# Moving the second query job ahead of four adapter products, and finishing the last projection one half at a time

### What does this kernel compute?

```python
xn = layernorm(x)                                   # x: (2, 1024, 512)
q, k, v = split(clip(xn @ w_qkv.T, -8, 8))          # 512 wide each
q, k = layernorm(q) * w + b, layernorm(k) * w + b   # then 32 heads of 16
scores = q @ k.T / 4 + slope[h] * (key - query)     # causal
s = (softmax(scores) @ v) @ w_out.T
h = einsum('bsd,nrd->nbsr', xn, lora_A)             # 8 adapters of rank 16
lora = einsum('nbsr,nor->bso', h, lora_B * coef)
g = silu(xn @ W.T + bias + lora)
out = x + s * g
```

### What does the change do?

TensorE's list takes Q1 ahead of W0 to W3 instead of behind them. VectorE's list is ordered to match: f1 and the later steps of Q0 are moved around, and taking Q1 and its statistics come ahead of and between the takings of the W products. ScalarE computes Q1's deviation (sQ1) behind z0. As Q1 has a lower number among the jobs, the waits of SyncE and GpSimd for "Q1 is out" are over earlier. In the last chunk of the projection TensorE does all matmuls of the first half of the rows and then those of the second; VectorE alone multiplies and adds, half by half, and GpSimd's add is gone.

```diff
-STAGE1 = ("... T00 V2 X7 T01 W0 W1 W2 W3 Q1 K4 T10 K5 T11 K6 K7 V3 V4 T20 V5 T21 "
+STAGE1 = ("... T00 V2 X7 T01 Q1 W0 W1 W2 W3 K4 T10 K5 T11 K6 K7 V3 V4 T20 V5 T21 "
...
-VECTOR1: "... l0 eQ0 gQ0 f0 c6 f1 GQ0 RQ0 nQ0 eV2 c7 f2 f3 eW0 eW1 eW2 eW3 eQ1 gQ1 GQ1 RQ1 nQ1 eK4 ..."
+VECTOR1: "... l0 eQ0 f0 f1 gQ0 c6 GQ0 eV2 c7 RQ0 nQ0 f2 f3 eQ1 gQ1 eW0 GQ1 eW1 RQ1 nQ1 eW2 eW3 eK4 ..."
...
-SCALAR1: "... sQ0 h7 t2 t3 z0 z1 z2 z3 sQ1 t4 t5 ..."
+SCALAR1: "... sQ0 h7 t2 t3 z0 sQ1 z1 z2 z3 t4 t5 ..."
...
-                pool.wait_ge(res_in, 16)
-                pool.wait_ge(y_gated, 1)
-                pool.tensor_tensor(y[:, 0, :], y[:, 0, :], x_res[:, 0, :], ALU.add).then_inc(y_done[0], 1)
...
                     pe.wait_ge(a_hi, c + 1)
-                    for u in tiles:
+                    low_of = 1 if c == DC - 1 else len(tiles)
+                    for i, u in enumerate(tiles):
                         for w in range(2):
                             pe.matmul(out_bank[u], aT[:, 0, c, u * P:(u + 1) * P], wo_split[:, w, c, :], start=(c == 0 and w == 0), stop=False)
-
-                    pe.wait_ge(ring_done, RING_JOBS.index(("channels", c, 0)) + 1)
-                    for u in tiles:
-                        mm = pe.matmul(out_bank[u], aT[:, 1, c, u * P:(u + 1) * P], wo_split[:, 0, c, :], start=False, stop=(c == DC - 1))
-                        if c == DC - 1:
-                            mm.then_inc(projected, 1)
+                        if i + 1 < low_of:
+                            continue
+
+                        pe.wait_ge(ring_done, RING_JOBS.index(("channels", c, 0)) + 1)
+                        for x in tiles if c < DC - 1 else (u,):
+                            mm = pe.matmul(out_bank[x], aT[:, 1, c, x * P:(x + 1) * P], wo_split[:, 0, c, :], start=False, stop=(c == DC - 1))
+                            if c == DC - 1:
+                                mm.then_inc(projected, 1)
...
                 for u in range(QT):
                     v.wait_ge(projected, u + 1)
                     v.tensor_tensor(y[:, u, :], out_bank[u], gate[:, u, :], ALU.mult).then_inc(y_gated, 1)
-
-                v.wait_ge(y_gated, QT)
-                v.tensor_tensor(y[:, QT - 1, :], y[:, QT - 1, :], x_res[:, QT - 1, :], ALU.add).then_inc(y_done[QT - 1], 1)
+                    v.wait_ge(y_gated, u + 1)
+                    v.tensor_tensor(y[:, u, :], y[:, u, :], x_res[:, u, :], ALU.add).then_inc(y_done[u], 1)
```

More of the change, by code:

```diff
@@ L91 @@
 QUADS = PAIRS // 2
-STAGE1 = ("X0 X1 K0 X2 K1 X3 K2 X4 K3 V0 X5 V1 Q0 X6 T00 V2 X7 T01 W0 W1 W2 W3 Q1 K4 T10 K5 T11 K6 K7 V3 V4 T20 V5 T21 "
+STAGE1 = ("X0 X1 K0 X2 K1 X3 K2 X4 K3 V0 X5 V1 Q0 X6 T00 V2 X7 T01 Q1 W0 W1 W2 W3 K4 T10 K5 T11 K6 K7 V3 V4 T20 V5 T21 "
           "V6 Z0 M0 M1 M2 M3 M4 Z1 V7").split()
@@ L104 @@
 VECTOR1 = ("a0 A0 r0 b0 a1 A1 w0 r1 b1 c0 w1 c1 a2 A2 a3 A3 r2 b2 eK0 r3 b3 gK0 GK0 c2 a4 A4 RK0 nK0 r4 b4 c3 eK1 gK1 a5 GK1 A5 eK2 RK1 nK1 c4 "
-           "gK2 r5 b5 GK2 a6 A6 eK3 RK2 nK2 c5 gK3 r6 b6 GK3 eV0 a7 RK3 nK3 A7 eV1 r7 b7 l0 eQ0 gQ0 "
-           "f0 c6 f1 GQ0 RQ0 nQ0 eV2 c7 f2 f3 eW0 eW1 eW2 eW3 eQ1 gQ1 GQ1 RQ1 nQ1 eK4 gK4 f4 GK4 f5 RK4 nK4 eK5 gK5 f6 GK5 f7 RK5 nK5 "
+           "gK2 r5 b5 GK2 a6 A6 eK3 RK2 nK2 c5 gK3 r6 b6 GK3 eV0 a7 RK3 nK3 A7 eV1 r7 b7 l0 eQ0 "
+           "f0 f1 gQ0 c6 GQ0 eV2 c7 RQ0 nQ0 f2 f3 eQ1 gQ1 eW0 GQ1 eW1 RQ1 nQ1 eW2 eW3 eK4 gK4 f4 GK4 f5 RK4 nK4 eK5 gK5 f6 GK5 f7 RK5 nK5 "
            "eK6 gK6 GK6 RK6 nK6 eK7 gK7 GK7 RK7 nK7 eV3 eV4 f8 f9 eV5 f10 f11 eV6 eZ0 M0 M1 M2 M3 M4 eZ1 eV7").split()
 SCALAR1 = ("x0 k0 x1 k1 h0 k2 k3 h1 x2 x3 v0 v1 sK0 h2 x4 h3 v2 v3 sK1 q0 x5 q1 h4 sK2 q2 q3 x6 h5 sK3 x7 h6 t0 t1 sQ0 h7 t2 t3 "
-           "z0 z1 z2 z3 sQ1 t4 t5 sK4 t6 t7 sK5 sK6 sK7 t8 t9 t10 t11").split()
+           "z0 sQ1 z1 z2 z3 t4 t5 sK4 t6 t7 sK5 sK6 sK7 t8 t9 t10 t11").split()
 WEIGHTS = "kvqz"
```

### What did one profiled run look like?

One profiled execution on the slowest core, in us unless ns is written; L12 is line 12 of the kernel. 1 busy time (PEld: TensorE's weight loads), 2 busy tenths in 40 slices (PEclk: granted clock), 3 DMA queues, 4 the chain that ended last, 5 costly groups with the idle time before them and its releaser, 6 DMA issues. The chain is left out here.

```text
span 174.6 us, 3457 instructions; the slowest of 8 cores (170.4 to 174.6 us)
## 1 busy us (share of the span) xinstructions
PE 159.3 (91%) x1306; PEld 121.2 (69%) x1306; DVE 124.6 (71%) x335; ACT 82.2 (47%) x144; POOL 65.7 (38%) x63
## 2 busy tenths in 40 slices
PE   7589999989989999959888999999999999999970
PEld 2268887974867888848665777777777767778640
DVE  0687889999689875617399879797987969750143
ACT  3264544234536103600646556566566787657300
POOL 6167287134976603686404285700002222000002
PEclk9999999999999999996999999999999999999999
DMA  6999863016579999999999999900000000000003
GB/s 176 237 315 239 296 212 148 6 60 240 180 162 218 137 159 254 200 236 145 241 275 246 216 201 304 201 10 4 0 4 0 6 0 0 4 0 0 4 0 120
DMA packets 10511, 23.81 MB, mean 136 GB/s; under 512 B 1536, under 2 KB 1536, under 8 KB 9984
## 3 DMA queue, kind: packets, MB, share of 16 engines
q1 hardware_dynamic: 9824, 19.94, 47.5%
q0 software_dynamic: 384, 3.15, 8.3%
q10 hardware_dynamic: 288, 0.52, 1.3%
HBM read 14.69 MB, written 4.72 MB: 111 GB/s over the span
## 5 line engine op out<-in xcount | busy, mean ns | idle before, releaser
L607 ACT ACTIVATE p_region<-psum 128x1024 f32<-128x1024 f32 (+1 forms) x48 | 37.5, 812 | 27.1 <-PE psum L769 27.1
L974 DVE CUSTOM_DVE_ANT_0 psum<-psum,causal 128x512 f32<-128x512 f32 x64 | 38.5, 643 | 0.2 <-PE psum L733 0.2
L696 PE MATMUL psum<-region_k,xT 128*128 128x512 f32 x96 | 25.5, 419 | 0.0
L696 PE MATMUL psum<-region_v,xT 128*128 128x512 f32 x96 | 23.9, 399 | 0.0
L458 POOL TENSOR_TENSOR p_region<-full,p_region 128x512 fp32r<-128x512 f32 x12 | 15.6, 1314 | 21.5 <-DVE full L949 19.0
L696 PEld LDWEIGHTS psum<-region_k,xT 128*128 128x128 f32 x96 | 18.7, 201 | 4.1
L696 PEld LDWEIGHTS psum<-region_v,xT 128*128 128x128 f32 x96 | 17.7, 188 | 3.9
L794 PE MATMUL psum<-p_region,v_all 128*17 128x96 f32 (+7 forms) x512 | 20.2, 288 | 0.0
L794 PEld LDWEIGHTS psum<-p_region,v_all 128*17 128x17 f32 x512 | 12.2, 97 | 7.9 <-issue 1.3
L978 DVE TENSOR_REDUCE top<-psum 128x1 f32<-128x512 f32 x16 | 11.0, 689 | 8.7 <-PE psum L733 8.7
L519 POOL TENSOR_TENSOR wo_split<-wo_raw,wo_split 128x512 fp32r<-128x512 f32 x4 | 5.1, 1283 | 30.7 <-ACT wo_split L647 30.7
(11 more groups left out here) (111 smaller groups left out, 318.4 us busy)
## 6 DMA issues: line engine op xcount, KB each, us to landing
k_scratch<-p_region SPq DMA_DIRECT2D x12, 256.0 KB, 2.8
xt<-x_keys SPq DMA_DIRECT2D x8, 256.0 KB, 6.2
qbd<-p_region SPq DMA_DIRECT2D x5, 256.0 KB, 9.1
w_raw<-w_v SPq DMA_DIRECT2D x1, 1024.0 KB, 10.2
w_raw<-w_q SPq DMA_DIRECT2D x1, 1024.0 KB, 6.1
w_raw<-w_z SPq DMA_DIRECT2D x1, 1024.0 KB, 5.0
qbd<-aux_q POOLq DMA_DIRECT2D x4, 256.0 KB, 9.9
q_scratch<-p_region SPq DMA_DIRECT2D x4, 256.0 KB, 11.7
```

What stands on the lines that cost most here:

```text
L607: act.activation(prob[n % NPROB][:, EXP_AT[e]:EXP_AT[e] + EXP_COLS[e]], src, ACT.Exp).then_inc(exp_done, 1)
L696: mm = pe.matmul(dst, xT[:, a, c, tokens], w_split[which][:, w, c, :], start=(j == 0 and c == 0), stop=(j == 2 and c == DC - 1))
L974: return v.tensor_tensor_reduce(src[:, cols], src[:, cols], causal[:, 2 * GK - w:2 * GK], 1.0, MASKED, ALU.add, ALU.max, t[:, 0, m:m + 1])
```

### What were the times without the change?

| | us |
|---|---|
| time, median of 3 runs | 177.09 |
| the profiled execution's own time | 176.42 |
| its span on the slowest core (core 0) | 174.6 |
| spans of the eight cores | 170.4 to 174.6 |
| TensorE's matmuls busy | 159.3 (91%) |
| VectorE busy | 124.6 (71%) |
| ScalarE busy | 82.2 (47%) |
| GpSimd busy | 65.7 (38%) |

### What was expected?

The prediction took TensorE to bound the kernel, its matmuls busy for 91% of the span. It summed 1.1 us up to the first maxima and 0.4 us at the end to 1.5 us gained: 175.6 us, range 174.0 to 177.2 us.

### Did it help?

New time over old: 1.0129, so slower.

The changed kernel takes 178.74 us (median of 6 runs, 177.55 to 180.51) against 176.82 us before (median of 6), a ratio of 1.0129 with a 95% interval from 1.0091 to 1.0167. It is slower, where 175.6 us was forecast. In some runs of every kernel one die is slow and the time goes up to 189 us; the ratios and the ranges given as undisturbed leave such runs out, the medians don't. The profiled execution took 179.11 us; its spans on the eight cores go from 172.1 to 177.3 us and have a mean of 174.2 us, where before they had a mean of 172.4 us.

A forecast was written before the change was run, and what follows sets the result against it.

The forecast's parts named there:

- Step one: Turning of the queries: the four products cover the query norm, so turning starts without a wait; about 0.6 us gained.
- The starting point: First maxima before the change: they were taken to wait 1.9 us for transfers of keys.
- Step two: First maxima: earlier key reload plus the carried 0.6 us start them 0.6 to 2 us earlier; 1.1 us taken.
- Step three: End of the projection: with GpSimd silent an add takes 0.67 us, not 1.32 us; 0.4 us gained.
- The way to the other side: End costs 0.9 us more, full DMA engines swallow stage 1's gain: 178.0 us; chance 0.09 for slower by over 0.3%.

### Why was the prediction wrong?

**The main cause.** The change let 768 KB of auxiliary rows start late. GpSimd issues them behind the low parts of the gate's weight, which wait for the adapters' products, and the products now come behind Q1. Against the turning of the first queries the issue moved from 0.3 to 2.8 us. By 4 us behind that turning the DMA engines have moved 10.25 MB instead of 10.54 MB (means of the eight cores), and the stretch that follows finds them full (from 8 us behind the turning up to the first maxima a mean busy share of 1.05 before the change and 1.04 after). Before the change they moved 4.65 MB in the 21.7 us from there to the first maxima; at that rate 0.29 MB are 1.4 us, by estimate. TensorE pays at the first maxima, which wait for placed keys: 1.3 to 1.8 us in the mean over the cores, against 0.24 us before. Four experiments show it from both sides. With the old lists and the old end and only this issue made late, the kernel took 180.34 us (ratio 1.0143), and 179.82 us (ratio 1.0183) when GpSimd's other work kept its time. With the changed lists and the issue made early, it took 174.28 us (ratio 0.9869), and 175.14 us (ratio 0.9883) when the issue went between the low parts of the gate's weight.

**Step one, 0.6 us gained at the turning of the queries.** Right, and more than that: from the start of the value job ahead to the turning it takes 14.91 us instead of 15.77 us, 0.86 us less on every core at full clock. The first idle stretch grew from 0.70 to 1.3 us, as Q1 waits for the last input tile, but the waits of 0.5 us each for the turned keys ahead of it and for Q1's norm behind it are gone.

**The starting point.** The prediction took a wait of 1.9 us ahead of the first maxima as the kernel's. It was that of core 0, the slowest; of the other seven cores one waited 0.02 us and six not at all. There was little left to gain there on most cores.

**Step two, the first maxima start 0.6 to 2 us earlier because the reload of the first keys is released nearly 4 us earlier.** This is the step that failed. First, the reload did not move by 4 us. SyncE's list holds eight stores of turned keys ahead of it, and the reload goes out when these are through, 10.3 us behind the start of the value job V2 on core 6 (47.57 - 37.25) instead of 12.4 us on core 0 before (47.32 - 34.88): 2.1 us earlier. Its row before, on core 0:

```profile
47.32 1.92 SPq L340 DMA_DIRECT2D region_q<-k_scratch  x3
```

and after, on core 6:

```profile
47.57 1.94 SPq L340 DMA_DIRECT2D region_q<-k_scratch  x3
```

This transfer was not what the first maxima waited for either: before the change it had landed 22 us ahead of them, and they wait for the placing of the last keys. Second, the prediction counted what Q1 releases and left out what the four adapter products (W0 to W3) hold back when they come later, which is the main cause above. From the turning to the first maxima it takes 27.7 to 28.4 us with the new lists and GpSimd's list as it was, at full clock, against 25.66 us before: 2.1 to 2.7 us lost where 0.5 us more was to be gained.

**A second loss in the same stretch.** VectorE's norm of key tile K4 takes 3.16 us instead of 0.57 us (second trace of the changed kernel), as two operations of GpSimd, the low parts of the turned queries, now start 0.32 us behind it and no longer 1.00 us ahead of it. The norm of the last key tile then comes late, and TensorE waits for it 0.76 us in the mean of the cores ahead of turning those keys; on core 0 of that trace:

```profile
67.63 1.09 PE L705 MATMUL psum<-ident,p_region 128*128 128x128 f32 x8 [0.73 <-DVE p_region L937]
```

With the rows issued ahead of the gate weight's low parts this wait is gone and the one for transfers all but gone (0.05 and 0.21 us on two cores). The wait for the norm is not needed for the loss: with a pause put ahead of the turning of the queries it was gone, and TensorE still waited 2.42 us for transfers at the first maxima. How much the collision adds to that wait in the changed kernel was not measured apart: with the collision at 2.24 us and the rows issued between the gate weight's low parts, two cores of eight still waited at the first maxima. The Trainium skill, page "SBUF — State Buffer", section "SBUF: two separate sides", says that VectorE and GpSimd share a pair of ports as an exclusive lock, held for the whole instruction by the one that starts first. The trace agrees that one waits for the other, with 0.57 us against 3.16 us. On the order it does not: the norm that waited was recorded as starting first, 0.14 us ahead of GpSimd's operation in the first trace.

**Step three, the end.** Right in kind: with GpSimd silent an add takes 0.69 us, where it took 1.32 us beside GpSimd's. The gain was 0.28 us instead of 0.4 us, because the first half's product starts 1.13 us behind the last low part of the channels and not 0.97 us, and the four operations with their hand-overs take 2.74 us. The new end alone measured 176.32 us against 176.79 us, a ratio of 0.9989 (0.9945 to 1.0034), which cannot be told from no change.

**The way to the other side.** The prediction's strongest way to a slower kernel had two parts: an add of 1.32 us whatever GpSimd does, and full DMA engines that swallow what stage 1 gains, for 178.0 us in all. The add took 0.69 us, so that this figure lies near the measured 178.74 us is in part luck. The second part happened and more: stage 1 gave back over twice its gain. But the prediction named no transfer that would come later, and held a slower kernel for unlikely.

**The sum.** From the means of the cores: 0.86 us gained up to the turning, 2.08 us lost from there to the first maxima (27.74 against 25.66 us, in the second trace of the changed kernel, at full clock), 0.28 us gained at the end, gives 0.94 us lost. The mean span of the eight cores rose by 1.0 us in that trace (173.4 against 172.4 us) and by 1.8 us in the first profiled run, whose clock was slow for a while. The measured loss is 1.9 us. The time is that of the slowest core, and the waits differ by core; the clock may have a part in it as well, as below. How the rest divides no run shows: the new lists with the old end came out at a ratio of 1.0059, and the whole change measured again at 0.65% more than the kernel before, where the first measurement had 1.0129.

**What stays open.** In the first trace after the change the granted clock stood at 0.81, between the two levels of 1.2 and 2.4 GHz, for 4 to 15 us from 50.5 us on. The mean granted clock of the eight cores was 0.965 to 0.974 in all six runs of that measurement, and 0.980 and 0.986 in the two undisturbed runs of the repetition, so the slow stretch was probably in all six. In a second trace of the same kernel, and in that of its stage 1 alone (178.29 us, ratio 1.0059), it was 1.00 there. So the change doesn't need it to be slower, but whether the change makes it more frequent, and how much of the 1.9 us it took, was not settled.

### What carries over to other kernels?

When a job moves ahead of others in one engine's list, follow not only what it releases but everything that the jobs behind it held up to now: here a third engine's in-order list had transfers behind its share of those jobs. DMA engines that are full later did not catch up here on what they were given late (0.29 MB short at the start of that stretch), so what feeds them should go out as soon as its target is free. Put the issue ahead of arithmetic that it does not need; moved so, the same change made the kernel 1.3% faster (0.9869, from 0.9812 to 0.9927). The early issue was not tried in the kernel before, so how much of that gain it would have given by itself is open.

### What did the runs show of the hardware?

A VectorE operation that meets GpSimd can wait for two operations of GpSimd that follow each other closely, and how the starts lie decides. The norm started 0.14 us before GpSimd's first operation in the first trace (55.65 and 55.79 us) and ended behind the second one. Started 0.57 us behind the first operation, it took 2.24 us, again until both were through. Started 1.00 us behind it, as before the change, it took 0.57 us.

A wait ahead of the first maxima can cost twice. Core 3 of the kernel before with the auxiliary rows issued 5.4 us behind the turning of the queries, from 78 us on, where it had waited 3.55 us:

```profile
78.00:80.00 2.00, 0.00 (x0) 0.00 (x0) 0.00 (x0) 0.00 (x0) 0.40 (x1) 1.00 1.09 169
80.00:84.00 4.00, 3.96 (x12) 3.26 (x13) 3.35 (x11) 0.00 (x0) 1.83 (x1) 0.58 1.18 325
84.00:90.00 6.00, 5.46 (x27) 4.48 (x26) 1.87 (x5) 3.02 (x4) 2.74 (x3) 1.00 1.09 276
```

The granted clock falls to its lower level of 1.2 GHz for most of the 4 us behind the idle time (mean 0.58), and the stretch from the first maxima to those of the second pair takes 9.35 us instead of 7.9 us. Four of that kernel's eight cores show it, and core 0 of the kernel before, which had waited 1.88 us, does too. A core that had waited 2.77 us, with the new lists and the old end, does not (7.94 us), so the length of the wait alone does not decide it. The core that pays it was the slowest one, before the change (core 0) and in the first trace after it (core 6). With the changed lists and the rows issued ahead of the gate weight's low parts none of the eight cores pays it, which may be part of why that kernel was faster than expected.

The clock of 0.81 was seen on all cores of both dies in one trace, the first one after the change. The Trainium skill, page "TensorE: Matmul & The Clock Gate", part 1, tells of a peak-current limiter that takes a whole die to 13/16 of the clock when three or more of its cores run dense matmuls, and holds it while the load lasts. The level agrees with the 0.81 of that trace. The rest does not: there the clock came back to 1.00 within 4 to 15 us with the matmuls going on, and with all eight cores at their matmuls the traces of the same kernel again, of the kernel before and of the seven kernels built for the experiments show 1.00 from 20 to 66 us on all eight cores.
